# One two-bank instruction for each pair of exps and of maxes, with the PSUM banks dealt out anew, in a fused attention and expert block

**Trace summary.** How to read it: one execution, slowest core, us unless ns; L and a number is a source line. 1 busy time by engine, 2 the same in 40 slices (tenths; PEclk the granted TensorE clock), 3 DMA queues, 4 the chain that set the end, 5 groups by cost and what they waited for, 6 DMA issues and landing times.

```text
span 1144.7 us, 24592 instructions
## 1 busy us (share of the span) xinstructions
PE 984.4 (86%) x6458; PEld 407.5 (36%) x6459; DVE 895.5 (78%) x2098; ACT 815.5 (71%) x1808; POOL 677.9 (59%) x938
## 2 busy tenths in 40 slices
PE   4689999989988999989898999999798988799990
PEld 2222223223232322323232322323124766677770
DVE  7778989898988989898898989898963563355555
ACT  2268888888878888888788888888696654355550
POOL 6324162857557484856657484855347877766663
PEclk9669999999999999999999999999899999899995
DMA  8221121313122221211222121212013333455676
GB/s 257 67 65 39 49 61 34 88 55 99 53 66 57 57 82 36 85 52 56 52 70 66 43 87 31 84 42 68 15 50 83 78 86 83 122 157 169 168 231 225
DMA packets 98604, 96.32 MB, mean 84 GB/s; under 512 B 21861, under 2 KB 77778, under 8 KB 98514
## 3 DMA queue, kind: packets, MB, share of 16 engines
q1 hardware_dynamic: 89810, 77.34, 24.2%
q0 software_dynamic: 8704, 17.97, 4.6%
HBM read 40.91 MB, written 28.60 MB: 61 GB/s over the span
## 4 chain that ended last, share of the span: by engine, by line
PE 45%; DVE 18%; issue 13%; POOL 11%; DMA 4%; SPq 4%; ACT 4%; DVEq 1%; POOLq 0%; ACTq 0%
DVE maxes L1274 13%; PE ps L840 10%; PE ps L887 7%; PE ps L812 6%; PE ps L822 6%; PE ps L903 5%; PE ps L895 3%; ACT probs L1042 3%; POOL rest L1461 2%; PE ps L755 2%; PE ps L747 2%; PE ps L772 1%; DMA q_st<-shift_l 1%; PE ps L881 1%; POOL h L1489 1%
## 5 line engine op out<-in xcount | busy, mean ns | idle before, releaser
L1274 DVE TENSOR_REDUCE maxes<-ps 128x1 f32<-128x512 f32 x1024 | 648.8, 683 | 81.6 <-PE ps L822 71.8
L1042 ACT ACTIVATE probs<-ps 128x512 f32<-128x512 f32 x1024 | 558.7, 602 | 85.7 <-PE ps L812 81.8
L840 PE MATMUL ps<-probs,v_aug 128*32 128x512 f32 x2048 | 275.4, 610 | 0.8 <-ACT o_aug L1037 0.8
L812 PE MATMUL ps<-q_st,k_st 64*128 64x512 bf16 x1024 | 203.2, 393 | 42.8 <-ACT probs L1042 34.4
L822 PE MATMUL ps<-k_st,q_st 62*128 62x512 bf16 x1024 | 203.7, 394 | 40.3 <-DVE maxes L1274 39.0
L812 PEld LDWEIGHTS ps<-q_st,k_st 64*128 64x128 bf16 x1024 | 49.5, 93 | 291.1 <-ACT probs L1042 222.7
L1498 POOL TENSOR_TENSOR shift_h<-shift_n,one 16x128 bf16<-16x128 f32 x64 | 24.9, 389 | 215.3 <-ACT shift_n L1020 215.0
L1544 POOL DMA_INDIRECT xs_d<-h,rows_o x128 | 125.2, 978 | 35.9 <-issue 35.9
L1393 DVE COPY probs<-ps 88x256 f32<-88x256 f32 x144 | 60.5, 420 | 109.5 <-PE ps L895 100.7
L887 PE MATMUL ps<-wgu_t,probs 128*128 x288 | 117.1, 489 | 8.8 <-issue 3.9
L1081 ACT COPY probs<-ps 128x128 f32<-128x128 f32 x143 | 37.9, 265 | 75.1 <-PE ps L881 73.9
(11 more groups left out here) (215 smaller groups left out, 1222.0 us busy)
## 6 DMA issues: line engine op xcount, KB each, us to landing
q_st<-q_parts SPq DMA_DIRECT2D x96, 128.0 KB, 2.4
k_st<-k_parts SPq DMA_DIRECT2D x96, 128.0 KB
probs<-ys_d SPq DMA_DIRECT2D x24, 256.0 KB, 4.2
q_st<-xs_d SPq DMA_DIRECT2D x72, 65.0 KB
k_st<-xs_d SPq DMA_DIRECT2D x72, 65.0 KB, 2.0
probs<-L_attn_x SPq DMA_DIRECT2D x4, 1024.0 KB, 8.4
x_r<-L_attn_x SPq DMA_DIRECT2D x16, 256.0 KB, 2.8
x_d<-x_s SPq DMA_DIRECT2D x16, 256.0 KB, 2.1
```

What stands on the lines that cost most here:

```text
L812: mm = pe.matmul(ps[:, bank_of(EXP_BANK, side, step), :], k_st[b % 2][rows, j, P * t:P * (t + 1)], q_st[b % 2][rows, j, :], start=True, st ...
L840: mm = pe.matmul(ps[VW * i:VW * (i + 1), PV_BANK, :], v_aug[bp % 2][:, hh, GROUP * gp + i, :], probs[:, gp % 2, i, S * hh:S * (hh + 1)], s ...
L1042: act.activation(probs[:, g % 2, pair_at + side, S * t:S * (t + 1)], ps[:, bank_of(EXP_BANK, side, step), :], ACT.Exp, scale=SCALE).then_i ...
L1274: dve.tensor_reduce(maxes[g % 2][:, side, hh // 2, tile:tile + 1], ps[:, bank_of(SCORE_BANK, side, step), :], AX.X, ALU.max).then_inc(maxe ...
```

**Starting point.**

| | before |
|---|---|
| median of 3 runs | 1147.08 us (1146.91 to 1151.74) |
| time of the profiled execution | 1146.91 us |
| its span in the profile | 1144.7 us |
| PE busy | 984.4 us (86%) |
| PE weight load busy | 407.5 us (36%) |
| DVE busy | 895.5 us (78%) |
| ACT busy | 815.5 us (71%) |
| POOL busy | 677.9 us (59%) |
| chain that ended last, by engine | PE 45%, DVE 18%, issue 13%, POOL 11% |

**Computes.**

```python
q = q.reshape(b, s, NUM_HEADS, D_K).transpose(0, 2, 1, 3)   # likewise k, v
scores = jnp.einsum('bhqd,bhkd->bhqk', q, k) / math.sqrt(D_K)
attn = jax.nn.softmax(scores, axis=-1)
out = jnp.einsum('bhqk,bhkd->bhqd', attn, v)
...
g = jnp.einsum('btd,eid->btei', x, wg)      # INTER = 176
u = jnp.einsum('btd,eid->btei', x, wu)
h = jax.nn.silu(g) * u
expert_out = jnp.einsum('btei,edi->bted', h, wd)
y = jnp.sum(gating[..., None] * expert_out, axis=-2)
```

**Modification.** Each pair of exps becomes one instruction over two neighbouring banks, and so does each pair of maxes. The plain scores get two areas of two banks (banks 0 to 3), used in turn; the transposed scores get one area of two banks (4 and 5). TensorE now makes the plain scores of a step ahead of the transposed ones, and waits for the exps of the step before in full; for the plain scores it waits for the maxes of the step before the last. VectorE takes the sum with the residual (`take_x1`) behind the maxes of its step and not ahead of them. In the expert stage the weights of gate and up lie in two tensors, and the up-projection of a tile is two matmul calls of 176 columns.

```diff
@@ -61,7 +61,7 @@
 RSTD, NMR, CA, SA, GA, GABO = 0, 4, 8, 9, 10, 11
 PV_BANK, MISC_BANK = 6, 7
 XT_BANK, GU_BANK, HT_BANK, Y_BANK = 0, 1, 3, 4
-SCORE_BANK, EXP_BANK = 0, 3
+EXP_AREA = 2
 STEPS = NH * QT // 2
 AHEAD_STEPS = 16
@@ -130,12 +130,6 @@
 
 
 
-def bank_of(first, side, step):
-
-
-    return first + 1 + step % 2 if side else first
-
-
 def rows_by_four(v):
@@ -207,7 +201,8 @@
         mod = sb("mod", [P, 3, NB])
         gtmp = sb("gtmp", [P, 3, NB])
         row_s = sb("row_s", [NB, ROW_N])
-        wgu_t = sb("wgu_t", [P, 2, NC, P])
+        wg_t = sb("wg_t", [P, NC, P])
+        wu_t = sb("wu_t", [P, NC, P])
         wd_t = sb("wd_t", [HALF, 2 * NE, D])
         prm = sb("prm", [P, NB, PRM])
         mv = sb("mv", [P, NT, 2])
@@ -747,7 +742,7 @@
                         mm = pe.matmul(misc[:, P * t:P * (t + 1)], h_t[:, P * t:P * (t + 1)], wvT,
                                        start=True, stop=True)
                 elif kind == "shift":
-                    wait(pe, maxes_done, lambda n: 4 * GROUP * (NG * n + g + 1), n, d)
+                    wait(pe, maxes_done, lambda n: 2 * GROUP * (NG * n + g + 1), n, d)
                     mm = pe.transpose(misc[0:4 * QT, 0:P], maxes[g % 2][:, :, :, :].rearrange("p a c q -> p (a c q)"), ident[:, :])
                 elif kind == "o":
                     wait(pe, pv_taken, lambda n: NG * n + g + 1, n, d)
@@ -803,25 +798,25 @@
                     j, js, bs = 2 * g + hh // 2, (2 * g + hh // 2 + GROUP) % PAIRS, b + (g + 2) // NG
                     for half in range(2):
                         t, step = 2 * (hh % 2) + half, 2 * k + half
-                        if exps:
-                            if hh == 0 and half == 0:
-                                wait(pe, shift_stacked, lambda b: 32 * (NG * b + g + 1), b, d)
-                            wait(pe, exps_done, lambda b: 2 * (STEPS * b + step) - 1, b, d)
-                            for side in range(2):
-                                rows = slice(SIDE * side, SIDE * side + SHIFT + 2)
-                                mm = pe.matmul(ps[:, bank_of(EXP_BANK, side, step), :], k_st[b % 2][rows, j, P * t:P * (t + 1)],
-                                               q_st[b % 2][rows, j, :], start=True, stop=True)
-                            mm.then_inc(st_ready, 1)
                         if looks:
                             if k == 8 and half == 0:
                                 for i in range(2):
                                     wait(pe, stacked[i], lambda b: 16 * STACK_DMAS * (b + 2), b, d)
-                            wait(pe, maxes_done, lambda b: 2 * (STEPS * b + step + AHEAD_STEPS) - 1, b, d)
+                            wait(pe, maxes_done, lambda b: STEPS * b + step + AHEAD_STEPS - 1, b, d)
                             for side in range(2):
                                 rows = slice(SIDE * side, SIDE * side + SHIFT)
-                                mm = pe.matmul(ps[:, bank_of(SCORE_BANK, side, step), :], q_st[bs % 2][rows, js, P * t:P * (t + 1)],
+                                mm = pe.matmul(ps[:, 2 * half + side, :], q_st[bs % 2][rows, js, P * t:P * (t + 1)],
                                                k_st[bs % 2][rows, js, :], start=True, stop=True)
                             mm.then_inc(scores_ready, 1)
+                        if exps:
+                            if hh == 0 and half == 0:
+                                wait(pe, shift_stacked, lambda b: 32 * (NG * b + g + 1), b, d)
+                            wait(pe, exps_done, lambda b: STEPS * b + step, b, d)
+                            for side in range(2):
+                                rows = slice(SIDE * side, SIDE * side + SHIFT + 2)
+                                mm = pe.matmul(ps[:, 2 * EXP_AREA + side, :], k_st[b % 2][rows, j, P * t:P * (t + 1)],
+                                               q_st[b % 2][rows, j, :], start=True, stop=True)
+                            mm.then_inc(st_ready, 1)
                         if half:
                             weigh_values(b, g, hh, d)
                         misc_steps(b, k, half, d)
@@ -832,7 +827,7 @@
                 if 0 <= s - 1 < NS:
                     gp, bp = (g - 1) % NG, b + (g - 1) // NG
                     if hh == 0:
-                        wait(pe, exps_done, lambda b: 4 * GROUP * (NG * b + g), b, d)
+                        wait(pe, exps_done, lambda b: 2 * GROUP * (NG * b + g), b, d)
                         wait(pe, pv_taken, lambda b: NG * b + g - 1, b, d)
                         if gp == 0:
                             wait(pe, misc_drained, lambda b: at["v", b] + 1, b, d)
@@ -872,7 +867,7 @@
 
 
             pe.wait_ge(map_step, MAP_STEPS)
-            pe.wait_ge(exps_done, 2 * STEPS * NB)
+            pe.wait_ge(exps_done, STEPS * NB)
 
             def turn_rows(m, q, d):
@@ -884,9 +879,11 @@
 
                 along(pe, xt_taken, lambda q: PAIR * q + m + 1, q, d)
                 along(pe, hid_ready, lambda q: PAIR * q + m - 1, q, d)
-                pe.matmul(ps[:, GU_BANK + m % 2, 0:2 * INTER].rearrange("p (a h) -> p a h", a=2), x_t[m % 2],
-                          wgu_t[:, :, :, :].rearrange("p a c h -> p a (c h)")[:, :, bass.ds(e * INTER, INTER)],
-                          start=True, stop=True).then_inc(gu_ready, 1)
+                for i, w in enumerate((wg_t, wu_t)):
+                    mm = pe.matmul(ps[:, GU_BANK + m % 2, INTER * i:INTER * (i + 1)], x_t[m % 2],
+                                   w[:, :, :].rearrange("p c h -> p (c h)")[:, bass.ds(e * INTER, INTER)],
+                                   start=True, stop=True)
+                mm.then_inc(gu_ready, 1)
 
             def turn_hidden(m, q, d):
                 along(pe, hid_ready, lambda q: PAIR * q + m + 1, q, d)
@@ -977,7 +974,7 @@
                 act.copy(mod_r[:, :, :].rearrange("p a d -> p (a d)"), ps[0:NB, SETUP_MOD2 % 2, 0:3 * D]).then_inc(setup_drained, 1)
                 for i, (w, c0, n, width) in enumerate(FFN_GROUPS):
                     act.wait_ge(setup_filled, SETUP_FFN + i + 1)
-                    act.copy((wd_t if w == 2 else wgu_t[:, w, :, :])[:, c0:c0 + n, :].rearrange("p k d -> p (k d)"),
+                    act.copy((wg_t, wu_t, wd_t)[w][:, c0:c0 + n, :].rearrange("p k d -> p (k d)"),
                              ps[0:width, (SETUP_FFN + i) % 2, 0:P * n]).then_inc(setup_drained, 1)
 
             def prm_of(n):
@@ -1038,9 +1035,8 @@
                         if 0 <= s < NS:
                             pair_at = 2 * (hh // 2)
                             wait(act, st_ready, lambda b: STEPS * b + step + 1, b, d)
-                            for side in range(2):
-                                act.activation(probs[:, g % 2, pair_at + side, S * t:S * (t + 1)],
-                                               ps[:, bank_of(EXP_BANK, side, step), :], ACT.Exp, scale=SCALE).then_inc(exps_done, 1)
+                            act.activation(probs[:, g % 2, pair_at:pair_at + 2, S * t:S * (t + 1)],
+                                           ps[:, 2 * EXP_AREA:2 * EXP_AREA + 2, :], ACT.Exp, scale=SCALE).then_inc(exps_done, 1)
                         other = misc_at(b, k, half)
                         if other and other[0] in ("hT", "q", "k", "v", "oT", "y", "h2T"):
                             misc_drain(*other, d)
@@ -1262,19 +1258,18 @@
                             if spot == AGGR_AT:
                                 wait(dve, x1_stats, lambda b: 4 * b, b, d)
                                 wait(dve, h2_ready, lambda b: b - 1, b, d)
-                        x1 = misc_at(b, k, 0) if t == 2 else None
-                        if x1 and x1[0] == "x1":
-                            take_x1(x1[1], d)
                         if looks and t % 2 == 0:
                             step, tile = 2 * k + t // 2, 2 * (hh % 2) + t // 2
+                            area = step % 2
                             if hh == 0 and t == 0 and s >= 0:
                                 wait(dve, misc_filled, lambda b: at["shift", NG * b + g] + 1, b, d)
                             wait(dve, scores_ready, lambda b: STEPS * b + step + AHEAD_STEPS + 1, b, d)
-                            for side in range(2):
-                                dve.tensor_reduce(maxes[g % 2][:, side, hh // 2, tile:tile + 1],
-                                                  ps[:, bank_of(SCORE_BANK, side, step), :], AX.X, ALU.max).then_inc(maxes_done, 1)
+                            dve.tensor_reduce(maxes[g % 2][:, :, hh // 2, tile:tile + 1], ps[:, 2 * area:2 * area + 2, :],
+                                              AX.X, ALU.max).then_inc(maxes_done, 1)
                         other = (misc_at(b, k, 0) if t == 2 else misc_at(b, k - 1, 1) if t == 0 and k else None)
-                        if other and other[0] == "o":
+                        if other and other[0] == "x1":
+                            take_x1(other[1], d)
+                        elif other and other[0] == "o":
```

**After the run.** Change in run time: +1.3%.

| | before | after |
|---|---|---|
| median | 1148.82 us (4 runs, 1146.91 to 1151.74) | 1164.22 us (4 runs, 1160.67 to 1167.68) |
| ratio to before | | 1.0132 (95% interval 1.0092 to 1.0172) |
| start of the first exps | 61.1 us | 57.3 us |
| start of the last exps | 863.0 us | 876.5 us |
| from there to the end | 281.7 us | 285.0 us |

The account below looks back on a forecast made before the run. The prediction took no engine as full: a ring of TensorE, VectorE and ScalarE in program order bounds the attention stage. 1147 + 66 (exps) + 8 (expert stage) = 1221 us, rounded down to 1216, range 1165 to 1265.

Parts of the forecast that it names:

- a serial ring of exp, wait, matmul and exp: Attention stage: with one area the matmul can't run under the exp; 1.13 + 0.09 + 0.43 us, 1.65 us a step at least.
- the duration of the merged exp: ScalarE, attention stage: an exp of 1024 columns takes about 0.60 + 0.53 = 1.13 us, so nothing is gained on ScalarE.
- a shortest step of 1.65 us and a mean of 1.71: Attention steps: 1.65 us at least, 1.71 on average, 0.13 more than the 1.58 us before.
- lose 66 us by the exps: Attention stage: 0.13 us more a step over 512 steps, +66 us.
- 5 that the forecast had taken off: Whole kernel: the sum of 1221 us rounded down to 1216, since the ring hides some of ScalarE's other work.
- VectorE's saving: Attention maxes: merging saves perhaps 0.09 us and gets full double buffering, but VectorE no longer sets the pace; nothing credited.
- The rival that made this the whole story: Attention stage: if VectorE's maxes set most steps' pace, 512 x 0.09 = 46 us come off, about 1105 us; chance of faster 0.11.
- The expert stage, forecast +8 us: Up-projection: twice the matmuls and weight loads cost 0.03 to 0.1 us a tile over 144 tiles, +8 us.

**Why the kernel became slower, and less than was forecast.**

**The main cause.** Before, the transposed scores had three banks of PSUM; the merged exp left them two, filled and read as one area. With one area of two banks the exps of a step and the matmuls for the next can't overlap: 1.02 us of exp, then 0.49 us to the next one's start, 1.51 us at least for every step. Before, side 1 had two banks, TensorE refilled while the second exp ran, and undisturbed steps took 1.13 and 1.59 us in turn, 2.72 for two against 3.05 now. The exps' part alone (the merged exp over one area of two banks, all else as in the kernel before) made it 2.7% slower (1181.66 us), with the same 1.51 us steps and ScalarE's wait ahead of the exps up from 85.7 to 143.8 us. Dealing the areas the other way moved the floor to the maxes, 1.23 + 0.49 = 1.72 us a step, and the time to 1257.39 us.

**What hid half of it.** The rest of the change gives back about 1.4%: 1181.66 us became 1164.22. In the kernel before TensorE waited for VectorE's maxes in some steps (0.55 us where VectorE had routing work between them), and two such steps, 3.71 us before, took 3.39 with the exps' part alone and take 3.05 with the whole change. Merged maxes, a second area for them, the plain scores made first and the later residual sum came in together; which of the four does it wasn't separated. The residual sum comes once a batch, and the pair of steps behind it became 0.19 us shorter, so it can't be the bulk: 16 times that is 3 us.

Two more things made the loss smaller, and neither is VectorE. TensorE had waited 0.8 to 0.9 us in eight batches for a shift that GpSimd and a DMA deliver, so the short steps ahead of it had won little: in batches with this wait the first eight steps took up to 12.35 us before and take 12.45 now, in batches without it 11.29 and 12.44. And ScalarE had stood idle four times for 1.55 to 1.87 us, waiting for nothing, where the program's loop over pairs of batches starts anew. Every run with two exps instructions a step has these stretches (1.54 to 2.30 us), and none of the four with one has them. They cost the kernel before about 7 us, an estimate, which merging won back. What ScalarE does in them stays open.

**The direction, as forecast.** The forecast said that a merged exp makes a serial ring of exp, wait, matmul and exp, and that it costs more than the merging saves. The ring is there, with 0.06 + 0.43 us of hand-over where 0.09 + 0.43 was read.

**The size, wrong: the duration of the merged exp.** It was put at 0.60 + 0.53 = 1.13 us, though two exps back to back were known to take 1.09; it takes 1.02. From 512 to 1024 columns the instruction grows from 597 to 1024 ns at the median, 0.83 ns a column, and about 0.17 us are fixed; the forecast had 1.04 ns a column. So merging does gain on ScalarE, 1.02 us against 1.08 for two back to back. With the pair left as two instructions in the one area the shortest step was 1.57 us and the time 1187.37 us, 23 us longer; some 9 of them are ScalarE's idle stretches, which leaves about 14 us for 0.06 us in the ring. By that the 0.11 us by which the exp was too long are worth some 26 us, an estimate again. Forecast was a shortest step of 1.65 us and a mean of 1.71, measured 1.51 and 1.60. The attention stage was to lose 66 us by the exps; the exps' part alone, put into the kernel before, lost 32 (1181.66 us against 1150.00). That is 34 us less, and the 26 us of the exp's duration with the 7 us of idle stretches that merging removed come to about as much. The other terms of the 52 us between forecast and result are 17 us that the rest of the change gave back and up to 8 us in the expert stage, less 5 that the forecast had taken off and 2 by which the kernel before measured slower than its first median. The Trainium skill, "ScalarE: Activation LUTs", section "Rules for kernel authors", budgets about 0.83 ns an element beside a fixed 0.3 us for an activation with a pointer as its bias. The trace agrees on the slope. These exps have no pointer as bias, so that fixed part isn't theirs; the trace shows 0.17 us.

**The size, wrong again: VectorE's share.** The forecast put nothing down for VectorE's saving, since VectorE would no longer set the pace. That is nearly so after the change (7% of the chain that ended last). It overlooked that VectorE set the pace of some steps before it (18% of that chain), so taking that away had to be credited; with the maxes, their areas, the order and the residual sum changed as well, the kernel with the merged exps went from 1181.66 to 1164.22 us. The rival that made this the whole story, with 1105 us (1147 less 46 is 1101), was wrong: many steps weren't held by VectorE (those of 2.72 us for two), and these the ring lengthened to 3.05.

**The expert stage, forecast +8 us, at most a few found.** Twice the weight loads and matmul calls left the tile at 1.41 to 1.42 us, 5 ns longer at the median or 0.7 us over 144 tiles, and joining the up-projection again gave 1163.84 us against 1164.22, a difference well inside the intervals. The part behind the last exp took 280.3 to 283.4 us in the three profiled executions with one call and 283.7 to 288.2 in the five with two. Between the two kernels that differ in nothing else it was 283.4 and 285.0. So a cost of one or two microseconds is likely, and nothing points to eight.

**What stays open.** Whether two banks could give the overlap at all. Refilling and handing over side by side brought the short steps back, but TensorE then stood between its two matmuls, 0.75 us went by before the weighing, and two steps took 3.10 us: 1174.31 us in all, 2.1% over the kernel before, of which ScalarE's idle stretches are about 12 us, an estimate. So in this order two banks didn't give the overlap. Nor was the rest of the change run with the exps left as they were, two instructions over three banks, so what the plain scores made first and the later residual sum are worth by themselves isn't known.

**What to carry to other kernels.**

Before two instructions on two buffers are merged, find what the first one's end releases. If the refill started under the second, the merged form turns max(work, refill) into work + refill, here 1.02 + 0.49 us a step, and the fixed cost saved (0.06 us) is small beside it. Judge such a ring by groups of steps, not by the mean: a mean of 1.59 us hid pairs of 2.72 and of 3.7, and a change can lengthen the one and shorten the other. And look at a long step in every batch before an engine is blamed for it: behind the four pairs of steps that this change shortened stood four different waits, and three of these came in some batches only.

**What the runs showed of the hardware.**

- From the start of the pair of bf16 matmuls of 512 columns to the start of the instruction that reads them took 0.43 us, and from that instruction's end to the next matmul 0.05 to 0.06, for ScalarE and for VectorE alike, at a granted clock of 1.0 (2.4 GHz). In the first steps with exps (57 to 72 us), where the granted clock was 0.50 (1.2 GHz), the ring took 1.73 us in place of 1.51.
- Merging two reads of 512 columns into one of 1024 saved 0.06 us on ScalarE (1.08 to 1.02) and 0.06 on VectorE (1.287 for two back to back, 1.225 for one, at the median).
- ScalarE stood idle for 1.54 to 2.30 us, waiting for no semaphore, each time the loop over pairs of batches started anew, in the four runs with 1024 exps instructions, and not in the four with 512.
